# Two heads as row tiles with loads to every fourth partition, and seven half-tiles of the shared MLP inside the stage of projections and norms

**Profiler page.** The page is one execution under the profiler, slowest core; times in us unless marked ns, Lnnn a source line. Parts: engine busy times, 40 slices in busy tenths (PEclk is TensorE's granted clock), DMA queues, the critical chain, the costliest instruction groups (busy, mean ns, idle before and its releaser), DMA issues.

```text
span 672.8 us, 14425 instructions
## 1 busy us (share of the span) xinstructions
PE 604.2 (90%) x4445; PEld 535.3 (80%) x4446; DVE 390.5 (58%) x824; ACT 257.5 (38%) x519; POOL 252.8 (38%) x204
## 2 busy tenths in 40 slices
PE   1999699898998567989999999999999999999993
PEld 1889466656666445889999998999999999999993
DVE  7674588889784794689996443333333333333331
ACT  1554163535454125443333333433333333333331
POOL 5465234453524452333232223333343434334321
PEclk9999799999999888999999999999999999999996
DMA  7798955799985652757554263782736484712211
GB/s 231 268 294 260 260 144 143 196 273 276 287 258 191 189 150 88 261 170 233 182 169 173 87 257 79 283 290 46 270 65 227 103 294 109 227 31 39 39 17 22
DMA packets 68777, 120.76 MB, mean 179 GB/s; under 512 B 8225, under 2 KB 43553, under 8 KB 68737
## 3 DMA queue, kind: packets, MB, share of 16 engines
q1 hardware_dynamic: 58464, 108.42, 50.5%
q0 software_dynamic: 7488, 10.23, 8.9%
q10 hardware_dynamic: 2784, 1.59, 0.9%
HBM read 73.80 MB, written 46.40 MB: 179 GB/s over the span
## 4 chain that ended last, share of the span: by engine, by line
PE 66%; DVE 20%; issue 4%; DMA 2%; SPq 2%; ACT 2%; ACTq 1%; POOL 0%; POOLq 0%; DVEq 0%
PE bank L1068 11%; PE bank L1069 9%; PE bank L1070 9%; PE bank L1096 6%; PE bank L1099 5%; PE bank L1080 5%; PE bank L1098 4%; PE bank L905 4%; DVE nmax L1334 3%; DVE rinv L1358 3%; PE bank L972 3%; DVE xn L1261 2%; PE bank L939 2%; DVE mcol L1344 2%; PE bank L963 2%
## 5 line engine op out<-in xcount | busy, mean ns | idle before, releaser
L1566 DVE TENSOR_TENSOR act<-sg,bank 128x384 f32<-128x384 f32 x110 | 57.2, 520 | 173.1 <-PE bank L1070 152.6
L580 POOL TENSOR_TENSOR hl<-raw,hl 128x768 fp32r<-128x768 f32 x42 | 77.1, 1836 | 136.9 <-ACT hl L740 136.9
L663 POOL DMA_INDIRECT out<-ye,toki x39 | 61.8, 1585 | 164.9 <-ACT ye L822 128.5
L801 ACT ACTIVATE sg<-bank 128x384 f32<-128x384 f32 x110 | 51.1, 464 | 170.8 <-PE bank L1070 170.8
L1096 PE MATMUL bank<-ring,act_h 128*128 (+1 forms) x330 | 102.6, 311 | 5.2 <-DVE y_s L1591 3.9
L1068 PE MATMUL bank<-ring,xjh 128*128 x312 | 104.1, 334 | 3.5 <-issue 3.2
L1070 PE MATMUL bank<-ring,xjh 128*128 x312 | 100.7, 323 | 0.0
L1069 PE MATMUL bank<-ring,xjl 128*128 x312 | 100.5, 322 | 0.0
L1099 PE MATMUL bank<-ring,act_l 128*128 (+1 forms) x330 | 91.1, 283 | 0.0
L808 ACT ACTIVATE act_h<-bank 128x384 fp32r<-128x384 f32 x110 | 54.1, 492 | 77.5 <-PE bank L1080 77.5
L1098 PE MATMUL bank<-ring,act_h 128*128 (+1 forms) x275 | 77.8, 283 | 0.0
(11 more groups left out here) (179 smaller groups left out, 1180.4 us busy)
## 6 DMA issues: line engine op xcount, KB each, us to landing
split_tab<-hl SPq DMA_DIRECT2D x28, 704.0 KB, 4.0
ring<-split_tab SPq DMA_DIRECT2D x28, 704.0 KB
raw<-L_ffn_exp_wgu SPq DMA_DIRECT2D x32, 352.0 KB, 4.5
q_st<-qk_tab SPq DMA_DIRECT2D x48, 128.0 KB, 4.1
k_st<-qk_tab SPq DMA_DIRECT2D x96, 64.0 KB, 4.1
split_tab<-hl SPq DMA_DIRECT2D x7, 768.0 KB, 4.4
ring<-split_tab SPq DMA_DIRECT2D x7, 768.0 KB
ring<-split_tab SPq DMA_DIRECT2D x7, 640.0 KB
```

The lines of the kernel that those rows point to most:

```text
L580: pool.tensor_tensor(hl[r][:, 1, :], raw[r][:, :], hl[r][:, 0, :].bitcast(F32), ALU.subtract).then_inc(lo_rdy, 1)
L663: pool.indirect_dma_start(out[:, :], bass.IndirectOffsetOnAxis(toki[:, t:t + 1], 0), ye[t % DEEP][:, :], None, compute_op=ALU.add).then_in ...
```

**Starting point.**

| | us |
|---|---|
| time, median of 3 runs | 674.41 (674.26 to 675.18) |
| profiled execution: its own time | 674.83 |
| profiled execution: span | 672.8 |
| PE busy | 604.2 (90%) |
| VectorE (DVE) busy | 390.5 (58%) |
| ScalarE (ACT) busy | 257.5 (38%) |
| GpSimd (POOL) busy | 252.8 (38%) |
| attention, from one unit's copy of maxima to the next (135.68 to 147.52) | 11.84 |
| in that unit: values and row sums on TensorE | 1.93 and 1.91 |
| in that unit: eight reductions, reciprocal, product on VectorE | 5.3, 1.75, 0.42 |
| loop over segments, from one residual to the next (242.62 to 246.87) | 4.25 |
| first matmul of the shared MLP | 262.22 |
| third half-tile and fourth on TensorE (268.96 to 272.55 to 275.59) | 3.59, 3.04 |
| table of slots ready / first gather issued / first gathered tile turned on TensorE | 363.6 / 370.5 / 379.9 |

**Reference program.**

```python
# attention: 16 heads of 16; heads 0-7: segments of 256, heads 8-15: every second token of segments of 512
q, k, v = layernorm(x) @ Wq + bq, ctx @ Wk + bk, ctx @ Wv + bv
attn = softmax(q k^T / 4) v                         # per segment and head
x = x + (sigmoid(layernorm(x) @ Wg + bg) * attn) @ Wo + bo
# FFN on xt = layernorm(x), inter = 704
base = (silu(xt @ wgu[:, :704]) * (xt @ wgu[:, 704:])) @ wd
topw, topi = top_k(softmax(xt @ gate_w), 2)          # weights scaled to the sum 1
x = x + base + sum over the 2 chosen experts of topw * swiglu_mlp(xt, expert)
```

**Modification.** Scores: queries and keys of two heads lie on partitions 0 to 63 and 64 to 127, and the products of the two heads are issued one after the other on the two halves of the array, into different banks; before, one product over 128 partitions took both heads with zeros between their keys. The columns of Wq and Wk are reordered on the host so that a load of 4 KB rows goes to every fourth partition; 8 loads per unit instead of 12, and no zeroing of the key tiles. ScalarE copies values and row sums out of PSUM, VectorE normalises two units behind, TensorE takes values and row sums one unit behind.

Shared MLP: half-tiles 0 to 6 are issued inside the loop over segments that has the output projections and norms; that loop uses one bank for each of its two products instead of two. All logits move behind these half-tiles, and the routing steps start seven half-tiles later; one-hot columns come four instead of three per half-tile, from half-tile 21 instead of 13.

```diff
-QBUF, PBUF = 3, 6
+QBUF, PBUF = 3, 8
...
+        EARLY = NSEG - 1
+        BASE_H = [EARLY + (2 * TILES - 4 - EARLY) * n // (CHUNKS - BASE0 - 1) for n in range(CHUNKS - BASE0)]
-        HOT_H, HOTS = 13, 3
+        HOT_H, HOTS = EARLY + 14, 4
...
             # sync: load_unit
-                tab = qk_tab[u].rearrange("j (g r) t -> j r g t", g=PAIRS)
+                tab = qk_tab[u].rearrange("(v j) (r g) t -> j v r (g t)", v=2, g=PAIRS)
                 for c in range(2 * halves[0], 2 * halves[1]):
-                    rows = slice(2 * HDIM * c, 2 * HDIM * (c + 1))
-                    sp.dma_start(q_st[b][rows, :, :].bitcast(F32), tab[2 * (c // 2)]).then_inc(ld_unit[b], 16)
-                    for k in range(2):
-                        rows = slice(HDIM * (2 * c + k), HDIM * (2 * c + k + 1))
-                        sp.dma_start(k_st[b][rows, :, k * SEG:(k + 1) * SEG].bitcast(F32),
-                                     tab[1 + 2 * (c % 2)][k * HDIM:(k + 1) * HDIM]).then_inc(ld_unit[b], 16)
+                    for dst, src in ((q_st[b], tab[0, c // 2]), (k_st[b], tab[1, c % 2])):
+                        sp.dma_start(dst[c:P:4, :, :].rearrange("p g t -> p (g t)").bitcast(F32), src)\
+                            .then_inc(ld_unit[b], 16)
...
             # scalar
+            def take_values(u):
+                sc.wait_ge(pv_ps, u + 1)
+                if u >= 2:
+                    sc.wait_ge(o_ev, u - 1)
+                sc.activation(vsum[u % 2][:, :, :], view(bank[4], 2, SEG), ACT.Copy).then_inc(vsum_rdy, 1)
...
                 exps(u, 2)
                 exps(u, 3)
+                if u:
+                    take_values(u - 1)
                 split_high(FRONT_CHUNKS + 2 * u, 0, (FRONT_CHUNKS + 2 * u) // 2)
...
             # tensor: scores
                 for qb in range(2):
-                    n = 8 * u + 2 * hp + qb
-                    if n >= 2:
-                        pe.wait_ge(m_rdy, n - 1)
-                    pe.matmul(bank[6 + qb][:, :], q_st[u % QBUF][:, hp, qb * P:(qb + 1) * P],
-                              k_st[u % QBUF][:, hp, :], start=True, stop=True).then_inc(s_ps, 1)
+                    for k in range(2):
+                        n, rows = 8 * u + 2 * hp + k, slice(64 * k, 64 * (k + 1))
+                        if qb == 0 and n >= 2:
+                            pe.wait_ge(m_rdy, n - 1)
+                        last = pe.matmul(bank[6 + k][:, qb * SEG:(qb + 1) * SEG], q_st[u % QBUF][rows, hp, qb * P:(qb + 1) * P],
+                                         k_st[u % QBUF][rows, hp, :], start=True, stop=True)
...
             # tensor: scores_t
-                        pe.matmul(o, k_st[u % QBUF][:, hp, keys], q_st[u % QBUF][:, hp, :], start=True, stop=False)
-                        last = pe.matmul(o, pick[:, 2 * hp + k, :], mrow[u % 2][:, :], start=False, stop=True)
+                    for maxima in range(2):
+                        for k in range(2):
+                            n, rows = 8 * u + 2 * hp + k, slice(64 * k, 64 * (k + 1))
+                            o = bank[n % 4][:, kb * SEG:(kb + 1) * SEG]
...
+                            if maxima:
+                                last = pe.matmul(o, pick[rows, hp, :], mrow[u % 2][rows, :], start=False, stop=True)
+                            else:
+                                last = pe.matmul(o, k_st[u % QBUF][rows, hp, kb * P:(kb + 1) * P],
+                                                 q_st[u % QBUF][rows, hp, :], start=True, stop=False)
...
             # tensor: order of a unit
                 scores_t(u, 1)
                 if more:
                     scores(u + 1, 1)
-                scores_t(u, 2)
+                if u:
+                    values(u - 1)
                 if more:
                     scores(u + 1, 2)
+                scores_t(u, 2)
                 scores_t(u, 3)
                 if more:
                     scores(u + 1, 3)
-                values(u)
-                row_sums(u)
+                if u:
+                    row_sums(u - 1)
                 if more:
                     turn_maxima(u + 1)
+            values(UNITS - 1)
+            row_sums(UNITS - 1)
...
             # tensor: projections, norms and the first half-tiles
+            out_project(0, 0)
+            for s in range(NSEG + 2):
+                if s + 1 < NSEG:
+                    out_project(s + 1, (s + 1) % 2)
+                if s >= 3:
+                    base_half(s - 3)
+                if 1 <= s <= NSEG:
+                    transpose_tokens(s - 1, (s - 1) % 2)
+            for H in range(EARLY, 2 * TILES):
+                base_half(H)
...
             # vector
             def normalise_values(u):
-                chained()
-                ve.tensor_tensor(attn[:, SEG * u:SEG * (u + 1)], bank[4][:, 0:SEG], rinv[:, :], ALU.mult).then_inc(o_ev, 1)
+                ve.wait_ge(vsum_rdy, u + 1)
+                if u:
+                    ve.wait_ge(o_ev, u)
+                step(ve.reciprocal(rinv[:, :], vsum[u % 2][:, 1, :]))
+                ve.tensor_tensor(attn[:, SEG * u:SEG * (u + 1)], vsum[u % 2][:, 0, :], rinv[:, :], ALU.mult).then_inc(o_ev, 1)
...
                     maxima_columns(u + 1)
-                    maxima_rows(u + 1)
-                inverse_sums(u)
+                if u >= 2:
+                    normalise_values(u - 2)
+                if u + 1 < UNITS:
+                    maxima_rows(u + 1)
...
+            for s in range(NSEG + 2):
+                if s < NSEG:
+                    residual1(s, s % 2)
+                if s >= 2:
+                    token_low2(s - 2, s % 2)
+                if 1 <= s <= NSEG:
+                    norm2(s - 1, (s - 1) % 2, (s - 1) // 2)
+                if s >= 3:
+                    base_half(s - 3)
+            for H in range(EARLY, 2 * TILES):
+                base_half(H)
```

More of the change, by code:

```diff
@@ L168, in build @@
         q_st = [sb(f"q_st{b}", [P, PAIRS, SEG], F32R) for b in range(QBUF)]
-        k_st = [sb(f"k_st{b}", [P, PAIRS, 2 * SEG], F32R) for b in range(QBUF)]
-        nmax = [sb(f"nmax{h}", [P, 2, GH]) for h in range(2)]
+        k_st = [sb(f"k_st{b}", [P, PAIRS, SEG], F32R) for b in range(QBUF)]
+        nmax = [sb(f"nmax{h}", [P, 2, 2, PAIRS]) for h in range(2)]
         block1 = sb("block1", [P, 2, 2 * HDIM])
-        pT = [sb(f"pT{r}", [P, 2, 2, SEG]) for r in range(3)]
+        vsum = [sb(f"vsum{h}", [P, 2, SEG]) for h in range(2)]
+        pT = [sb(f"pT{r}", [P, 2, 2, SEG]) for r in range(PBUF - 3)]
         over = Zone(route.at, route.end)
         ctx2 = Zone(over.at, over.end).sb("ctx2", [P, NSEG - 2, 2 * D])
-        pT += [over.sb(f"pT{r}", [P, 2, 2, SEG]) for r in range(3, PBUF)]
+        pT += [over.sb(f"pT{r}", [P, 2, 2, SEG]) for r in range(PBUF - 3, PBUF)]
         over = Zone(front0, front0 + 4 * KD * D * 4)
-        pick = over.sb("pick", [P, GH, P], F32R)
+        pick = over.sb("pick", [P, PAIRS, P], F32R)
         mrow = [over.sb(f"mrow{h}", [P, SEG], F32R) for h in range(2)]
@@ L189, in build @@
         x2l = sb("x2l", [P, NSEG, KD, SEG], F32R)
[L192 to L194 removed]
+        zone = Zone(front0, front0 + 4 * KD * D * 4)
         sb = zone.sb
@@ L197, in build @@
         act = [sb(f"act{k}", [P, FA]) for k in range(2)]
+        xjl = [sb(f"xjl{h}", [P, KD, P], F32R) for h in range(2)]
+        zone = Zone(zone.end, zone.end + KD * D * 4 + 2 * D * 4)
+        ye = [zone.sb(f"ye{r}", [P, D]) for r in range(DEEP)]
+        zone = Zone(zone.end, zone.end + UNITS * SEG * 4)
+        sb = zone.sb
         act_h = [sb(f"act_h{k}", [P, FA], F32R) for k in range(2)]
@@ L200, in build @@
         y_s = [sb(f"y_s{h}", [P, 2, D]) for h in range(2)]
-        ye = [sb(f"ye{r}", [P, D]) for r in range(DEEP)]
-        xg = [sb(f"xg{r}", [P, D]) for r in range(DEEP)]
         xjh = [sb(f"xjh{h}", [P, KD, P], F32R) for h in range(2)]
-        xjl = [sb(f"xjl{h}", [P, KD, P], F32R) for h in range(2)]
+        zone = Zone(zone.end, front0 + FRONT)
+        logits_t = zone.sb("logits_t", [E, T])
+        xg = [zone.sb(f"xg{r}", [P, D]) for r in range(DEEP)]
         NT = 2 * NSEG
@@ L267, in build @@
         pv_ps = sem("pv_ps")
+        vsum_rdy = sem("vsum_rdy")
         o_ev = sem("o_ev")
@@ L324, in build @@
         GROUPS = NSEG // 2
-        LOGIT_BANK = (5, 6, 7, 6)
+        LOGIT_BANK = (6, 7, 6, 7)
         CHUNK_AT = [n * 2 * F for n in range(5)] + [8 * F + 2 * CHUNK]
@@ L603, in _ @@
             step(pool.memset(mcol[:, :, :].bitcast(F32), 0.0))
-            pool.tensor_tensor(pick[:, :, :], ident[:, 0:GH].unsqueeze(2).to_broadcast([P, GH, P]),
-                               ident[:, GH:2 * GH].unsqueeze(2).to_broadcast([P, GH, P]), ALU.add).then_inc(picks_rdy, 1)
+            one_of = [ident[:, r:r + PAIRS].unsqueeze(2).to_broadcast([P, PAIRS, P]) for r in (0, PAIRS, 64, 64 + PAIRS)]
+            step(pool.tensor_tensor(pick[:, :, :], one_of[0], one_of[1], ALU.add))
+            for rows in one_of[2:]:
```

(157 more changed lines are left out.)

33 lines of the change are left out of this document (10 added, 23 removed).

**Predicted.** VectorE was taken to bound attention, with DMA engines stopping a unit at 10.7 us, and the projections and norms stage. 674.4 less 12 for attention plus 3 for the half-tiles gave 665.4, said as 666 us; range 652 to 681.

**Outcome.** Run time went up by 0.6%.

The changed kernel takes 679.72 us (median; 675.95 to 682.2) beside 675.68 us for the kernel before (672.47 to 678.32) in the same comparison: the ratio is 1.006, 95% interval 1.0042 to 1.0078, so 0.6% slower: a small change, but clear of the noise. 666 us was forecast. The profiled execution spans 678.9 us.

What follows compares the result with a forecast made beforehand.

Steps and rivals of the forecast that it cites:

- The step of the forecast that failed: Loop over segments: with half-tiles a step goes from 4.3 to about 6 us, the stage grows by about 11 us.
- Attention's total: Attention stage: twelve units, shortened from 11.8 us each, give about 12 us.
- a unit was put at 10.7 us: Attention stage: the repeating unit falls from 11.8 to 10.7 us.
- GpSimd would meet the small steps on the maxima less often: Attention, VectorE: two tiny steps of 1.81 and 1.20 us should collide less with GpSimd's operations; no new size given.
- TensorE would drop below VectorE: Attention unit: side-by-side heads cut 3.8 us of products to about 1.9 and halve the first score pass, leaving VectorE longer.
- hold a unit at 10.7 us: Attention stage: DMA engines, busy all the time from 130 to 190 us, stop the unit's shortening at 10.7 us.
- What the half-tiles leave behind: Shared MLP after the loop: seven half-tiles fewer save 21 us, of which about 8 us are left after deductions.
- The terms that were taken off: Shared MLP after the loop: deductions from 21 us saved: logits 4 us, one-hot columns 4 us, first gather 5 us.
- the late logits: Shared MLP after the loop: three groups of logits return there, costing 4 us.
- four one-hot columns: Shared MLP half-tiles: four instead of three tokens' columns per half-tile press on a nearly full VectorE, costing 4 us.
- The first gather: Shared MLP: landing 2.7 to 7.1 us after issue, it has one half-tile to hide in, costing 5 us.
- The way to the other side that was named: VectorE meets GpSimd at every SBUF step: attention gains only 3 us, half-tiles lose 10, giving 681 us; slower 0.28.

**Why the prediction was wrong.**

*The main cause.* The change is slower because, in the loop over segments, ScalarE takes its work in order and the silu of a half-tile stands behind the copy of the next tokens, which waits for the last matmuls of TensorE's step. Silu, gate, low part and residual then run after TensorE's work instead of beside it, and TensorE waits for the residual, 4.36, 3.41 and 3.45 us in three steps. With ScalarE's order alone changed, silu first, the kernel took 662.8 us instead of 679.7, and the loop 45.8 us instead of 63.4. Two more links of that chain are in the change and were not varied by themselves while half-tiles were in the loop: VectorE takes the residual behind the gate, and the output projection has one bank instead of two, so that it must wait for the residual of the segment before. With one bank and no half-tile in the loop a step took 4.24 us.

*The step of the forecast that failed* is "a step goes from 4.3 to about 6 us, so the stage grows by about 11 us". A step took 9.6 us and the loop grew by 22.6 us (40.8 to 63.4) with six of the seven half-tiles in it, by 26.8 with all seven. The forecast named a loop through TensorE, ScalarE and VectorE, but gave no time to the wait at the head of ScalarE's queue; the diff held that order. With the silu ahead of the copy a step is 5.7 us and the loop, with all seven half-tiles, 9.0 us longer than with the attention part alone: close to the 6 and the 11 us that were forecast. With the chunk alone taken from in front of the silu the kernel still took 676.8 us, so the copy's wait is what counts. The clock does not set the loop apart from the one before: 0.80 was granted over both, and 0.93 with the silu first, each a mix of stretches at the two levels, 1.2 and 2.4 GHz. In the changed kernel the output projections at 231.79 and 250.50 us, after waits of 4.36 and 3.45 us, ran slow (1.22 us for two products), the one at 241.56, after 3.41 us, fast (0.70 us).

*Attention's total was about right, in part by luck.* Forecast: 12 us. With the attention part alone the kernel took 662.5 us beside 675.1, 12.6 less. But a unit was put at 10.7 us and mostly took 10.0; from the first unit's copy of maxima to the last, eleven units, the changed kernel gained 18.9 us (130.6 to 111.7). The first copy came 2.8 us later and the end of attention took 2.2 us longer, which the forecast had put at nothing, so that 13.9 us were left.

The forecast that GpSimd would meet the small steps on the maxima less often holds: 0.17 us each instead of 1.81 and 1.20. Before the change the longer one, from 135.68 to 137.49, ended with GpSimd's operation, from 135.63 to 137.46. The Trainium skill, page "SBUF — State Buffer", section "SBUF: two separate sides", says that GpSimd shares a pair of ports under an exclusive lock with those VectorE operations that run in a two-port mode or have two inputs in SBUF, and that the one that comes second waits for the other's whole instruction; the trace agrees, by these four times.

That TensorE would drop below VectorE does not hold. Between 100 and 200 us TensorE is busy 83.8 us and VectorE 73.0, and VectorE waits 21.5 us for score products, before the change 4.0. TensorE's saving was needed as well: with repeated products that put its time back, a unit at full clock took 11.85 us although the small steps stayed short.

*The DMA engines did not hold a unit at 10.7 us.* Two of the eight units from 106.5 to 189.4 us took 11.5 and 11.3 us instead of 10.0, though, and the two longest of TensorE's waits for a load, 0.9 and 1.2 us, lie in them; before the change it waited for no load between 100 and 200 us. The share of 1.00 between 150 and 170 us went with 262 GB/s before and 0.94 with 320 GB/s after. The loads come in fewer packets, 58,793 instead of 68,777 in all; that this is the reason was not tried.

*What the half-tiles leave behind* was put at 8 us. Counted with all seven in the loop, the time from there to the first expert matmul fell by 6.9 us (122.0 to 115.1). With the silu first it is 113.4 us, 9.6 less than the 123.0 with the attention part alone, and the loop is 9.0 us longer (49.2 against 40.2). So even with ScalarE's order mended, the half-tiles inside the loop earn nothing: 662.8 against 662.5 us.

The terms that were taken off are sized otherwise. With no half-tile in the loop, but the late logits and four one-hot columns kept, the kernel took 674.1 us, 11.7 more than with the attention part alone. The late logits, put at 4 us, cost about 6.5 there: 17 more products behind the loop at 0.23 us and 2.5 us of TensorE's waits for ScalarE's copies of them; the waits of 2.5 us stand in the changed kernel too. The four one-hot columns, put at 4 us, cost TensorE 1.5 us of waits in the changed kernel, three columns 0.8 before. VectorE is busy 10.00 of 10 us between 360 and 370 us, but it was so before the change too, between 322 and 332. The first gather, put at 5 us, cost little: TensorE waited 1.5 us for it.

*The way to the other side that was named*, VectorE meeting GpSimd at every step, did not happen; the sign went wrong by the half-tiles, for which 10 us were allowed and which cost 17.2 us by the times (679.7 against 662.5) and 19.9 by the stages (22.6 less 2.7).

**What to carry to other kernels.**

When work of one stage is threaded into the loop of another, write down each engine's order for one step and look, engine by engine, for a step that waits for another engine's last work while something behind it is needed early; an engine that is busy 2 of 10 us can set the loop. Put the short work that others wait for ahead of the copy that waits. Look also at work that was hidden in a loop bound by another engine, as the logits were here: moved out, it shows. When two parts of a change act in different stages, read each stage's own length before and after: the sum here hid a gain of 2.0% behind a loss of 2.7% (1.006 over 0.9798).

**What the runs showed of the hardware.**

Products over 64 partitions run side by side on the two halves of the array even when they are issued head after head: starts come two in each 0.12 us and in pairs of the same kind (two score products, then two maxima products), while the program lists four products of one head and then four of the other. The Trainium skill, page "TensorE: Matmul & The Clock Gate", section "The mechanism" in its part on packing, says that matmuls start and end strictly in program order; these starts do not agree with that, and here the measurement decides.

When a product of 128x256 on VectorE and an operation of GpSimd began within 0.01 us of each other, one of them waited, and which one it was decided a unit of the kernel with repeated products. From 158.11 the product took 2.07 us and GpSimd's operation, from 158.10, its usual 1.80; TensorE then waited 2.99 us for the maxima's rows, at a granted clock of 0.79 over the unit, which took 16.0 us. At 189.02 the product took 0.43 us and GpSimd's operation 2.11; TensorE waited 1.34 us, the clock was 1.00, and the unit took 11.85 us.
